# Expert stages with their gathers written out, a ring of twelve groups and 44 of 64 token tiles summed early

## The diff under test

The index tables go: each indirect DMA reads its column of `token_of_slot` or `slot` in place, and GpSimd's loops are written out. In the second expert stage the ring of row buffers grows from four groups to twelve, the early part grows from 32 to 44 token tiles (groups 0 to 23 hold their slots), the final sums have four gather buffers, two steps of sums follow each group from 25 to 35 (22 steps), and the other 10 steps run at the end of the same stage. TensorE's loop over the 36 groups is written out too.

```diff
-HALF_SLOT_TILES = SLOT_TILES[1] // 2
-SUM_FROM = HALF_SLOT_TILES // GROUP + 2
+EARLY = 44
+EARLY_GROUPS = (EARLY * K1 + E1) // GROUP
+ADDS_FROM = EARLY_GROUPS + 1
+WIDE_RING = 12
+SUM_RING = 4
...
-                        link(nc.vector.tensor_scalar(at_f[:, TILES * K // 2:], at_f[:, TILES * K // 2:], float(E1),
+                        link(nc.vector.tensor_scalar(at_f[:, EARLY * K:], at_f[:, EARLY * K:], float(E1),
...
-        def final_gather(pool, i, gb, gi):
-            q = i.par
-            if not i.first(2):
-
-                pool.wait_ge(final_sum, (i.n - 1) * K1)
-            nc.gpsimd.tensor_copy(gi[q].rearrange("p (i k) -> p i k", i=2),
-                                  slot[:, bass.ds(i.n * 2, 2), 0:K1]).then_inc(final_index, 1)
-            hold(pool, final_index, i.n + 1)
...
+        def final_gather(pool, n, gb):
+            q = n % SUM_RING
+            if n >= SUM_RING:
+
+                hold(pool, final_sum, (n - SUM_RING + 1) * K1)
+            for j in range(2):
+                for k in range(K1):
+                    at = (j * K1 + k) * D
+                    nc.gpsimd.indirect_dma_start(
+                        out=gb[q][:, at:at + D], out_offset=None, in_=ys,
+                        in_offset=bass.IndirectOffsetOnAxis(ap=slot[:, 2 * n + j, k:k + 1], axis=0),
+                    ).then_inc(final_in[q], 16)
...
+        def gather(pool, n, XE, arrived):
+            R = len(XE)
+            for c in range(GROUP):
+                nc.gpsimd.indirect_dma_start(
+                    out=XE[n % R][:, c * D:(c + 1) * D], out_offset=None, in_=ts,
+                    in_offset=bass.IndirectOffsetOnAxis(ap=token_of_slot[:, n * GROUP + c:n * GROUP + c + 1], axis=0),
+                ).then_inc(arrived[n % R], 16)
...
-                gather_and_store(block, XE, YE, groups, 0)
+                @block.gpsimd
+                def _(pool):
+                    for n in range(groups):
+                        if n >= 4:
+
+                            hold(pool, e["xt_psum"], n - 3)
+                        gather(pool, n, XE, slots_in)
...
-            XE = [carve(GROUP * D) for _ in range(4)]
+            XE = [carve(GROUP * D) for _ in range(WIDE_RING)]
...
+            gb = [carve(2 * K1 * D) for _ in range(SUM_RING)]
...
+                steps = lambda n: range(2 * (n - ADDS_FROM), 2 * (n - ADDS_FROM) + 2) if n >= ADDS_FROM else ()
+                overlapped = 2 * (groups - ADDS_FROM)
+
+                @block.gpsimd
+                def _(pool):
+                    for n in range(groups):
+                        if n >= WIDE_RING:
+
+                            hold(pool, e["xt_psum"], n + base - WIDE_RING + 1)
+                        gather(pool, n, XE, wide_in)
+                    for r in range(2):
+                        pool.wait_ge(results_out[r], 16 * (EARLY_GROUPS + base) // 2)
+                    pool.nop(nofuse=True)
+                    for n in range(EARLY // 2):
+                        final_gather(pool, n, gb)
+                    for r in range(2):
+                        pool.wait_ge(results_out[r], 16 * (groups + base) // 2)
+                    pool.nop(nofuse=True)
+                    for n in range(EARLY // 2, ITERS):
+                        final_gather(pool, n, gb)
...
-                        if sums[0] and c == GROUP - 1:
-                            final_add(dve, Step(i.m, i.c - SUM_FROM), final[0], final[2])
+                        if isinstance(i.n, int) and i.n < groups and c == GROUP - 1:
+                            for k in steps(i.n):
+                                final_add(dve, k, gb, res)
 
                     tiles_of(dve, body)
...
-        def finish():
...
+                    for n in range(overlapped, ITERS):
+                        final_add(dve, n, gb, res)
```

More of the change, by code:

```diff
@@ L82, in at @@
         return Quad(self.m4, self.c + k, self.base)
[L85 to L96, removed]
 def hold(eng, sem, value):
@@ L1237, in build @@
         e = {n: sem(n) for n in ("xt_psum", "xt", "h_psum", "clipped", "gated", "hidden", "ht_psum", "ht", "y_psum",
-                                 "y", "index")}
+                                 "y")}
         e1 = {n: sem(n) for n in ("h1_psum", "silu1", "hidden1", "ht1_psum", "ht1", "y1_psum")}
-        final_index = sem("final_index")
-        final_in = [sem(f"final_in{q}") for q in range(2)]
+        final_in = [sem(f"final_in{q}") for q in range(SUM_RING)]
+        wide_in = [sem(f"wide_in{q}") for q in range(WIDE_RING)]
         final_sum = sem("final_sum")
@@ L1246, in build @@
         out_rows = out.rearrange("b s d -> (b s) d").rearrange("(i p) d -> p i d", p=P)
-        def final_buffers():
-            return carve2(2 * K1 * D), carve2(2 * K1, I32), carve2(2 * D)
-        def final_gather(pool, i, gb, gi):
-            q = i.par
-            if not i.first(2):
-                pool.wait_ge(final_sum, (i.n - 1) * K1)
-            nc.gpsimd.tensor_copy(gi[q].rearrange("p (i k) -> p i k", i=2),
-                                  slot[:, bass.ds(i.n * 2, 2), 0:K1]).then_inc(final_index, 1)
-            hold(pool, final_index, i.n + 1)
[L1259 to L1270, removed]
+        def final_gather(pool, n, gb):
[9 more added lines that the diff above has]
+                    ).then_inc(final_in[q], 16)
@@ L1271, in final_add @@
+        def final_add(dve, n, gb, res):
+            q, r = n % SUM_RING, n % 2
+            dve.wait_ge(final_in[q], (n // SUM_RING + 1) * 16 * 2 * K1)
+            if n >= 2:
+                dve.wait_ge(stored[r], n // 2 * 16)
+            dve.nop(nofuse=True)
             for k in range(K1):
                 for j in range(2):
-                    xt = X[:, bass.ds(i.n * 2 + j, 1), :].rearrange("p i d -> p (i d)")
+                    xt = X[:, 2 * n + j, :]
                     at = (j * K1 + k) * D
-                    src = xt if k == 0 else res[q][:, j * D:(j + 1) * D]
+                    src = xt if k == 0 else res[r][:, j * D:(j + 1) * D]
@@ L1276, in final_add @@
                     last = nc.vector.scalar_tensor_tensor(
-                        res[q][:, j * D:(j + 1) * D], gb[q][:, at:at + D],
-                        wts[:, bass.ds(i.n * 2 + j, 1), k], src, ALU.mult, ALU.add)
+                        res[r][:, j * D:(j + 1) * D], gb[q][:, at:at + D],
+                        wts[:, 2 * n + j, k:k + 1], src, ALU.mult, ALU.add)
                 last.then_inc(final_sum, 1)
                 if k < K1 - 1:
-                    dve.wait_ge(final_sum, i.n * K1 + k + 1)
@@ L1283, in final_store @@
[L1283 to L1286, removed]
+                    dve.wait_ge(final_sum, n * K1 + k + 1)
+        def final_store(sp, n, res):
+            sp.wait_ge(final_sum, (n + 1) * K1)
+            sp.dma_start(out_rows[:, 2 * n:2 * n + 2, :],
+                         res[n % 2].rearrange("p (i d) -> p i d", i=2)).then_inc(stored[n % 2], 16)
@@ L1298, in quad_loop @@
                     body(m4, c)
[L1300 to L1381, removed]
@@ new lines, in gather, with store_results @@
+        def gather(pool, n, XE, arrived):
[5 more added lines that the diff above has]
+                ).then_inc(arrived[n % R], 16)
+        def store_results(sp, i, YE):
+            sp.wait_ge(e["y"], i.g + 1)
+            sp.dma_start(ys_rows[bass.ds(i.n, 1)].rearrange("a p c d -> p (a c) d"),
+                         YE[i.par].rearrange("p (c d) -> p c d", c=GROUP)
+                         ).then_inc(results_out[i.par], 16)
@@ L1435, in experts0, with _ @@
             with nc.Block() as block:
-                gather_and_store(block, XE, YE, groups, 0)
+                @block.gpsimd
[4 more added lines that the diff above has]
+                        gather(pool, n, XE, slots_in)
+                @block.sync
+                def _(sp):
+                    group_loop(sp, 0, groups, lambda m, c: store_results(sp, Step(m, c), YE))
+                    for q in range(2):
+                        sp.wait_ge(results_out[q], 16 * groups // 2)
                 @block.tensor
@@ L1547, in experts1, with _, every_tile @@
             AT = carve2(3 * P)
-            final = final_buffers()
+            gb = [carve(2 * K1 * D) for _ in range(SUM_RING)]
+            res = carve2(2 * D)
             A_, H_, C_, Y_ = bank[0], bank[1:5], bank[5], bank[6:8]
             with nc.Block() as block:
-                gather_and_store(block, XE, YE, groups, base, final)
-                def tiles_in_quads(eng, body):
-                    at = lambda k: Quad(0, k, base)
+                steps = lambda n: range(2 * (n - ADDS_FROM), 2 * (n - ADDS_FROM) + 2) if n >= ADDS_FROM else ()
[16 more added lines that the diff above has]
+                        final_gather(pool, n, gb)
+                @block.sync
+                def _(sp):
+                    group_loop(sp, 0, ADDS_FROM - 1, lambda m, c: store_results(sp, Step(m, c, base), YE))
+                    store_results(sp, Step(0, ADDS_FROM - 1, base), YE)
```

(54 more changed lines are left out.)

## The computation

```python
def _L1_ffn_ref(x, gate_w, w1, w3, w2):          # E = 8, K = 2
    scores = jax.nn.softmax(xf @ gate_w.T, axis=-1)
    expert_weights, expert_indices = jax.lax.top_k(scores, K)
    expert_weights = expert_weights / jnp.sum(expert_weights, axis=-1, keepdims=True)
    ...
    for e in range(E):
        m = (flat_idx == e)[:, None]
        xe = jnp.where(m, x_rep, 0.0)
        h = jax.nn.silu(xe @ w1[e].T) * (xe @ w3[e].T)
        out = h @ w2[e].T
        y = y + jnp.where(m, out, 0.0)
    y = jnp.sum(y.reshape(T, K, -1) * expert_weights[..., None], axis=1)
    return y.reshape(orig_shape)
...
x = x + _L1_ffn_ref(_layernorm(x, axis=-1), ...)
```

## Baseline

| what | value |
|---|---|
| time, median of 3 (lowest to highest) | 2034.29 us (2033.54 to 2034.76) |
| the profiled execution: its own time, its span | 2034.43 us, 2032.6 us |
| TensorE matmul busy, whole span | 1551.1 us (76%) |
| VectorE, GpSimd, ScalarE busy | 1210.9, 1199.5, 802.7 us |
| first expert stage, roughly | 525 to 920 us |
| second expert stage, roughly | 1570 to 1935 us |
| `finish` | 1935 to 2032 us |

### Its profile

How to read it: one execution, slowest core, us unless ns; L and a number is a source line. 1 busy time by engine, 2 the same in 40 slices (tenths; PEclk the granted TensorE clock), 3 DMA queues, 4 the chain that set the end, 5 groups by cost and what they waited for, 6 DMA issues and landing times. The chain is left out here.

```text
span 2032.6 us, 58857 instructions
## 1 busy us (share of the span) xinstructions
PE 1551.1 (76%) x21070; PEld 1134.8 (56%) x21071; DVE 1210.9 (60%) x3027; ACT 802.7 (39%) x1780; POOL 1199.5 (59%) x1657
## 2 busy tenths in 40 slices
PE   1999999609799999982777777787854999998800
PEld 1666666404477777761455555555532777776600
DVE  2677777699455555543788888888768222333312
ACT  1666666516333333321333333333325444444400
POOL 1667666300577777755777777777511634477566
PEclk9999999859899999996888888877775999999955
DMA  5111111000133333362311111111100222233322
GB/s 174 40 32 39 39 39 35 15 2 0 43 104 102 100 97 103 103 78 59 131 47 46 45 47 46 46 46 46 32 12 6 66 60 56 60 88 85 74 63 66
DMA packets 140639, 120.61 MB, mean 59 GB/s; under 512 B 21475, under 2 KB 126731, under 8 KB 140043
## 3 DMA queue, kind: packets, MB, share of 16 engines
q0 software_dynamic: 26112, 53.53, 11.7%
q1 hardware_dynamic: 114206, 65.84, 10.8%
q10 hardware_dynamic: 240, 0.12, 0.0%
HBM read 78.45 MB, written 40.97 MB: 59 GB/s over the span
## 5 line engine op out<-in xcount | busy, mean ns | idle before, releaser
L1354 POOL DMA_INDIRECT arena<-expert_rows,arena x432 | 420.6, 974 | 171.4 <-issue 119.4
L412 POOL DMA_INDIRECT arena<-slot_results,arena x256 | 250.9, 980 | 92.6 <-issue 59.5
L429 POOL TENSOR_TENSOR arena<-arena,head_of 128x1024 f32<-128x1024 f32 (+1 forms) x128 | 187.1, 1482 | 100.4 <-DVE arena L603 52.2
L1694 DVE TENSOR_TENSOR arena<-bank,arena 128x352 f32<-128x352 f32 x144 | 75.5, 524 | 243.9 <-ACT arena L1673 243.8
L1627 PE MATMUL bank<-W,arena 128*128 x576 | 196.8, 465 | 0.9 <-ACT arena L1685 0.9
L1455 PE MATMUL bank<-W,arena 128*128 x576 | 172.9, 396 | 0.0
L659 ACT ACTIVATE arena<-bank 128x512 f32<-128x512 f32 x256 | 132.2, 603 | 101.1 <-PE bank L819 99.2
L544 DVE TENSOR_REDUCE mx<-bank 128x8 f32<-128x512 f32 x256 | 157.8, 678 | 14.5 <-PE bank L782 14.5
L1260 POOL DMA_INDIRECT arena<-slot_results,arena x128 | 122.0, 953 | 55.4 <-issue 26.0
L1523 DVE TENSOR_SCALAR arena<-bank 128x256 f32<-128x256 f32 x144 | 61.1, 424 | 143.8 <-PE bank L1455 143.7
L1641 PEld LDWEIGHTS bank<-W,arena 128*128 128x128 f32 (+1 forms) x864 | 113.3, 191 | 39.4 <-issue 32.2
(11 more groups left out here) (186 smaller groups left out, 3633.0 us busy)
## 6 DMA issues: line engine op xcount, KB each, us to landing
slot_results<-arena SPq DMA_DIRECT2D x108, 256.0 KB
arena<-in_ctx SPq DMA_DIRECT2D x64, 128.0 KB, 2.3
expert_rows<-arena SPq DMA_DIRECT2D x64, 128.0 KB, 2.1
arena<-expert_rows,arena POOLq DMA_INDIRECT x432
arena<-slot_results,arena POOLq DMA_INDIRECT x384, 2.5
W<-in_w SPq DMA_DIRECT2D x1, 4096.0 KB, 12.1
X<-in_x SPq DMA_DIRECT2D x32, 128.0 KB, 2.2
out_x<-arena SPq DMA_DIRECT2D x32, 128.0 KB, 1.8
```

Source lines behind the costliest of these rows:

```text
L412: nc.gpsimd.indirect_dma_start(out=gb[q][:, k * D:(k + 1) * D], out_offset=None, in_=ys, in_offset=bass.IndirectOffsetOnAxis(ap=gi[q][:, k ...
L429: nc.gpsimd.tensor_tensor(dst[i.par].rearrange("p (b j k) -> p b j k", b=4, j=4)[:, :, 0:n, :], src[i.par].rearrange("p (b k) -> p b k", b ...
L1354: nc.gpsimd.indirect_dma_start(out=XE[q][:, c * D:(c + 1) * D], out_offset=None, in_=ts, in_offset=bass.IndirectOffsetOnAxis(ap=gi[i.table ...
```

## Timing with the edit

Change in run time: -2.9%.

The changed kernel takes 1976.37 us (median of 4, 1975.88 to 1978.59) where the kernel before takes 2034.51 us beside it: ratio 0.9712, 95% interval 0.9700 to 0.9724, so 58 us less. In a second set of runs the ratio was 0.9715 (0.9696 to 0.9733).

The account below looks back on a forecast made before the run. The prediction took GpSimd's indirect DMAs to set the pace where the change acts. From 2034 us it took 47 us for the second expert stage and its end and 10 us for the first: 1977 us, range 1962 to 1998.

Parts of the forecast that it names:

- A step costs 5.68 us because of the index copy and the wait for one of two buffers, and 5.1 without them: Final sums: a step of four starts 5.68 us after the last; with indices in place and four buffers, 5.1 us.
- From group 25 GpSimd sets the pace, 10.1 us a group: Second expert stage: GpSimd issues only sums, two steps or 10.1 us a group, and VectorE waits for them.
- The sum to 1985 us: Second expert stage and end: early steps end at 1919, late steps take 51 us, 1985 us instead of 2032.6.
- 18 copies in the first stage at 0.7 us, 10 us, all on the path: First expert stage: dropping 18 index copies at about 0.7 us each gives back some 10 us, all on the path.
- Slower, if bursts and written-out code stalled the engines: 108 groups: sum bursts hold up VectorE, written-out code stalls TensorE and GpSimd, 0.6 us each, 2042 us; chance slower 0.03.

## Review

### Why the prediction was right

It said 1977 us, within 1962 to 1998; 1976.4 us was measured. The mechanism of the second stage held; that the sum came within 1 us is luck, since two errors of size cancelled: the second stage and its end gave 54.1 us in the profiled executions where 47 were forecast, and all ahead of them 4.0 where 10 were, no more than the same code spreads there from one execution to another.

The main cause, outright: GpSimd's indirect DMAs for the final sums ran at the end with TensorE idle, and that end part fell from 97.1 to 55.3 us. It holds 10 steps instead of 16, and a step costs 5.0 us instead of 5.7. The six steps moved under the matmuls cost 7.4 us there and save 30.2 at the end, measured against the changed kernel with 32 early tiles. The part before the end became 12.3 us shorter all the same: TensorE's 15.5 us of waits for rows are gone, and the step is quicker there too (with the index copies put back that part took 13.9 us more). Shown by runs: with 32 early tiles instead of 44 the kernel took 27 us more than the changed one, with the index copies put back 26 us more, with both 40 us more. The two overlap, 53 us one by one and 40 together, since with fewer early steps GpSimd has time to spare: there the copies beside the matmuls cost 4.5 us instead of 13.9. With both put back 17 us are left against the kernel before; the profiled executions have 15.2 of it beside the matmuls and nothing ahead of the second stage. That these are the ring and the order of issue is argued from the waits for rows that went, not shown by a run.

- *A step costs 5.68 us because of the index copy and the wait for one of two buffers, and 5.1 without them.* The time was nearly right (5.0), half the reason wrong. With the copies put back and four buffers a step took 5.68 us again; with two buffers and no copy ten late steps took only 1.7 us more in all. The copy alone was it: 0.2 us, and 0.77 us in which GpSimd waits for its own result, in place of 0.30 us of issue.
- *From group 25 GpSimd sets the pace, 10.1 us a group.* Right: the stores of results come 10.03 us apart from group 26 to 34, and 11.4 us apart with the copies put back. With 32 early tiles they come 9.18 us apart beside the same two steps, at an unchanged pace of GpSimd, because it starts at 1788 us and has four steps ready when VectorE wants the first. So VectorE's burst of additions is not what slows them; it is GpSimd's pace together with its late start at 1802 us, after 14.2 us in which it waits for results to be stored.
- *The sum to 1985 us.* The early steps were to start 238 us after the stage's first gather and did after 237.3; they took 110.2 us for 112. From the last early gather to the first late one it took 6.8 us where 9 were allowed, and the end part took 55.3 us where 57 were. Small surpluses in each term make some 6 of the 7 us.
- *18 copies in the first stage at 0.7 us, 10 us, all on the path.* This step failed (and 18 times 0.7 would have been 12.6). The 0.7 us were taken from the sums, where GpSimd waits behind each copy. In the first stage a copy is issued one group ahead: 16 of them took 3.3 us, with 2.6 us of waiting behind them, in place of 4.8 us of issue, so about 1 us in all. With that stage's loops and copies put back alone the kernel took 5 us more, which is not clear of noise, and the changed code took 396.3 to 403.6 us for the stage in six profiled executions where the kernel before took 401.6. The gathers' own pace stayed, 262 in 340 us against 261, and TensorE still waited 18.0 us for rows instead of 20.5.
- *Slower, if bursts and written-out code stalled the engines.* Not seen: with its loop written out TensorE made 614 matmuls in 100 us between 1600 and 1700 us, against 608 before, and beside the sums it waited 5.1 us in all for VectorE's hidden product.

### What to carry to other kernels

Where one engine issues gathers at a fixed pace, count its issues by stretch: what it issues while another engine bounds the stage is nearly free, up to the point where it becomes the pace itself, and an order of issue that puts urgent gathers behind others makes the bounding engine wait. A tiny copy that feeds the next instruction of the same engine costs its wait, here 0.77 us behind 0.2 us; issued a group ahead, it cost next to nothing here. So read the cost of a copy from the stage that it stands in, and try each suspected part by itself: here the copy and the buffers both looked guilty, and only one was.

### What the runs showed of the hardware

GpSimd's indirect DMA of 128 rows of 512 bytes keeps nearly one pace in the second stage where nothing holds it: 0.94 us, 0.30 us of issue, 1.25 us from one to the next, beside busy matmuls and alone. In the first stage its mean was 0.98 us. Its row in the profile is not its data: the last gather's row, and the chain of waits with which the changed kernel ends (start, length, what):
```profile
1968.30 0.94 POOL L1245 DMA_INDIRECT arena<-slot_results,slot  x1 [0.30 <-issue]
...
1967.01 0.98 POOL arena L1245
1968.00 0.30 issue
1968.30 2.54 DMA arena<-slot_results,slot
...
1970.96 0.63 DVE arena L1262 x2
```
The last gather is issued from 1968.30 us and its data let VectorE start 2.66 us later. The Trainium skill, Perfetto Trace Analysis, section "DMA Instruction — SWDGE (GPSIMD)", says that the profiler's end of such an instruction is the end of descriptor generation and not of the data's movement; the trace agrees, 0.94 us for the one and 2.54 us for the whole.

Not expected: at the end of the first stage the same gathers become dear. The DMA queues of the kernel before, 860 to 930 us and then 700 to 760 us (packets, MB, share of 16 engines):
```profile
q0 software_dynamic: 1024, 2.10, 39.5%
...
q0 software_dynamic: 1472, 3.02, 21.2%
```
That is 13.2 us of the sixteen engines' time per MB against 4.2, and much the same in the changed kernel (38.0% for the same 2.10 MB). From 860 us on TensorE waited 9.8 us for rows in the kernel before and 8.3 us in the changed one, near half of its waits for rows from 560 us on; with the first stage's index copies put back it was 8.0. The last groups hold slots without a token, which by the code all read row 0; that this is the cause was not tried.
